# Attention beside a mixture of experts: projections and output products moved to other steps, and three orders on VectorE and ScalarE

## The chip, the cores and the metric

One core of one Trainium2 chip runs the whole program. The metric is the device time of one execution in microseconds (us). A core has five engines that run side by side and meet only at semaphores: TensorE (PE in the rows, its weight loads PEld), VectorE (DVE), ScalarE (ACT), GpSimd (POOL) and SyncE (SP), which issues the transfers.

## The reference

Eight sequences of 512 tokens, 128 wide. The first layer is causal attention with 16 heads of width 64, rotary positions on Q and K, biases, an output product and a residual; the second is a shared gated unit plus one of eight experts for each token. Each layer has a layer norm ahead of it.

```
h = layernorm(x)
q, k, v = h@Wq+bq, split(h@Wkv+bkv)
q, k = rope(q), rope(k)
p = softmax(where(causal, q k^T / 8, -inf))
x = x + (p v) @ Wo + bo
g = layernorm(x)
x = x + geglu_shared(g) + geglu_expert[argmax(g@Wg)](g)
```

## The kernel before

Attention comes first (`attention`), then the experts (`mixture`), which the change doesn't touch. A sequence is a batch b, eight of them; its 16 heads are done four at a time, in groups hg = 0 to 3, and g counts the groups of all batches, 0 to 31. Within a group the causal score blocks of one head fall into three units of 3, 3 and 4 blocks of 128 x 128, so a group has 4 x 3 = 12 steps, t = 0 to 11 (n counts steps over all groups).

The step is a software pipeline written out by hand, in program order on each engine:

- PE (L1048 on): the scores of unit n+3 (`scores`), the transposes of the probabilities of n+1 (`turn_p`), then the step's extra work, then the weighted values of n (`values`).
- ACT (L588 on): the exponentials of n+2 (`exp`), the high fp16 part of the transposed probabilities of n+1 (`pt_high`), then extra work.
- DVE (L797 on): the row maxima of n+3 (`rowmax`), then part of the extra work, the low part of the probabilities of n+1 (`pt_low`), then the rest of it.

So each unit goes PE, DVE, ACT, PE, ACT, DVE, PE, with about one step of room between two engines.

The extra work is in "chunks", PSUM tiles of 128 x 512 in `ps_m`, which has two banks used in turn. The kinds of chunk in a group: `KA`, `KB`, `QA`, `QB` (the halves of the K and Q projections for group g+2), `V01`, `V23` (the V projections for g+1), `OT0`, `OT1` (transposes of the last group's attention output), `WO` (the output product, in two halves of three matmuls each), and in some groups one or two more: `BACK` (group 1, transposes the batch's result back), `LNT` (group 1, transposes the next batch's normalised x), `LN2` and `LG` (group 2, for the second norm and the router). `SLOT_OF` (L50) gives each kind its step; the table also fixes the order of the chunks (`chunks_of`), and with it their banks. `WO` has its first half in the step before its slot. Before a chunk PE waits until the bank's last user, the chunk two places earlier, has been read (`bank_read`).

Who reads a chunk: ACT reads KA, KB (`k_bias`, L542) and QA (`q_bias`, L548), QB is read by DVE (`q_products`, L694), OT by ACT (`ot_copy`) and DVE (`ot_low`), WO by DVE (`accumulate`), LNT by ACT (`xt_high`) and DVE (`xt_low`, L686). V is split in two parts: ACT takes the high part (`v_first`, L555), PE subtracts it in PSUM (`v_rest`, L1027), ACT takes the rest (`v_second`, L561).

POOL turns K and Q by the rotary angles in the order of `group_work` (L459): Q's rotation and its high and low parts, the next batch's norm in group 0 (`norm_rows`, which needs `ln_stats` of DVE), the product of QA (`q_first`), the second norm in group 1, the products of KA and KB, K's rotation and parts. SP copies the parts into `stack`, from which the scores are made.

Of the kernel before, what the change touches and what calls it, by code (L numbers as in the profile page):

```python
# [46 lines left out]

KA, KB, QA, QB, OT0, OT1, V01, V23, WO, BACK, LNT, LN2, LG = range(13)

SLOT_OF = {OT0: 1, OT1: 2, BACK: 3, LN2: 3, QA: 4, KA: 5, KB: 6, WO: 7, LNT: 8, LG: 8, QB: 8, V01: 9, V23: 10}  # L50
FIRST_CHUNKS = 11
EARLY = 6
FILLS = 13
# [2 lines left out]
def chunks_of(hg, last=False):  # L56
# [5 lines left out]
    kinds += {1: [BACK] if last else [BACK, LNT], 2: [LN2, LG]}.get(hg, [])  # L62
    return sorted(kinds, key=lambda k: (SLOT_OF[k], -k))


def chunks_before(hg, kind, last=False):

    return sum(len(chunks_of(i, last)) for i in range(hg)) + chunks_of(hg, last).index(kind)
# [6 lines left out]
def chunk_at(b, hg, kind, last=False):  # L75

    n = chunks_before(hg, kind, last)
    return FIRST_CHUNKS + CHUNKS_PER_BATCH * b + n, (FIRST_CHUNKS + n) % 2
# [13 lines left out]
def attention(nc, ctx, x, wqk, wv, wo, bqk, bv, bo, tables, x_res, xn2, logits, xt2_all, zeros_to, consts, far, w_shared, w_experts):  # L92
# [3 lines left out]
    def sem(name):  # L96
        return ctx.enter_context(nc.semaphore(name))
# [90 lines left out]
    with ExitStack() as pctx:  # L188
# [30 lines left out]
        kbd = sem("kbd")  # L219
# [288 lines left out]
        def _(act):  # L508
# [41 lines left out]
            def v_first(G, c, par, at, first):  # L550
                m, bank = at
                act.wait_ge(chunk, m + 1)
                if not first:
                    act.wait_ge(pvd, STEPS * (G - 1) + 3)
                nc.scalar.activation(v_parts[:, par, 0, 2 * c:2 * c + 2, :].rearrange("p t d -> p (t d)"), ps_m[:, bank, :],  # L555
                                     ACT.Copy, scale=V_DOWN).then_inc(v1, 1)
# [17 lines left out]
            def pt_high(n, j):  # L574
                u = j % NU
                act.wait_ge(turned, n + 4)
                act.wait_ge(pvd, n + 1)
                nc.scalar.copy(pt_hi[u][:, :, :].rearrange("p k q -> p (k q)"),  # L578
                               ps_pt[:, j % 2, 0:len(UNITS[u]) * P]).then_inc(pthi, 1)
# [7 lines left out]
            def batch(b, last):  # L587
                for hg in range(NG):  # L588
                    tail = last and hg == NG - 1
                    G = NG * b + hg + 1  # L590
                    for t in range(STEPS):
                        j = STEPS * hg + t
                        if not (last and j + 2 >= BSTEPS):
                            exp(BSTEPS * b + j + 2, j + 2)
                        if not (last and j + 1 >= BSTEPS):
                            pt_high(BSTEPS * b + j + 1, j + 1)
                        for c in range(2):
                            if t == SLOT_OF[(OT0, OT1)[c]]:
                                ot_copy(c, chunk_at(b, hg, OT0 + c, last))
                        if not tail:  # L600
                            for c in range(2):
                                if t == SLOT_OF[(V01, V23)[c]]:
                                    v_first(G, c, (hg + 1) % 2, chunk_at(b, hg, (V01, V23)[c], last), False)
                                if t == SLOT_OF[(V01, V23)[c]] + 1:
                                    v_second(G, c, (hg + 1) % 2, chunk_at(b, hg, (V01, V23)[c], last))
                        if t == SLOT_OF[QA] and not (last and hg >= NG - 2):
                            q_bias(G + 1, (hg + 2) % NG, chunk_at(b, hg, QA, last))
                        for kind in (KA, KB):
                            if t == SLOT_OF[kind] and not (last and hg >= NG - 2):
                                k_bias(G + 1, kind, (hg + 2) % NG, chunk_at(b, hg, kind, last), False)  # L610
                        if hg == 2 and t == SLOT_OF[LN2]:
                            xt2_copy(b, chunk_at(b, hg, LN2, last))
                        if hg == 1 and not last and t == SLOT_OF[LNT]:
                            xt_high(b + 1, chunk_at(b, hg, LNT, last))
# [33 lines left out]
        def _(dve):  # L648
# [35 lines left out]
            def xt_low(b, bank):  # L684
                dve.wait_ge(xt_h, b + 1)
                nc.vector.tensor_tensor(xt_lo[:, b % 2, :], ps_m[:, bank, :], xt_hi[:, b % 2, :], ALU.subtract).then_inc(xt_l, 1)  # L686
# [100 lines left out]
            def wo_low():  # L787
                dve.wait_ge(woh, 1)
                nc.vector.scalar_tensor_tensor(out=wo_lo[:, :, :], in0=wo_raw, scalar=wo_up, in1=wo_hi[:, :, :],
                                               op0=ALU.mult, op1=ALU.subtract).then_inc(wol, 1)  # L790

            def batch(b, last):
                for hg in range(NG):
                    tail = last and hg == NG - 1
                    g = NG * b + hg
                    for t in range(STEPS):
                        j = STEPS * hg + t  # L797
                        if t == STEPS - 1:
                            normalise(g, 0)
                        if not (last and j + 3 >= BSTEPS):  # L800
                            rowmax(BSTEPS * b + j + 3, j + 3)
                        if t == 0:

                            normalise(g - 1, 1)
                        for c in range(2):
                            if t == SLOT_OF[OT0 + c] + 1:
                                ot_low(g, c, chunk_at(b, hg, OT0 + c, last))
                        if not (last and j + 1 >= BSTEPS):
                            pt_low(BSTEPS * b + j + 1, j + 1)
                        if g == 0 and t == 2:  # L810
                            w_low(4)
                        if g == 0 and t == 4:
                            wo_low()
                        if t == SLOT_OF[QB] and not (last and hg >= NG - 2):
                            q_products(g + 2, 1, (hg + 2) % NG, chunk_at(b, hg, QB, last), False)
                        if t == SLOT_OF[WO]:

                            accumulate((hg + NG - 1) % NG, g, chunk_at(b, hg, WO, last))
                        if hg == 1 and t == SLOT_OF[BACK]:
                            residual(b, chunk_at(b, hg, BACK, last))  # L820
                        if t == STEPS - 2:
                            reciprocals(g, hg % 2)
                        if hg == 1:
                            if t == 4:
                                dve.wait_ge(resd, b + 1)
                                nc.vector.memset(wait_pad[:, :], 0.0)
                                ln_stats(b, b, stats2, mv2, ln2)
                        if hg == 2 and t == SLOT_OF[LG]:
                            take_logits(b, chunk_at(b, hg, LG, last))
                        if hg == 0 and t == 3 and not last:  # L830
                            ln_stats(b + 2, b + 1, stats, mv, ln)
                        if hg == 1 and not last and t == SLOT_OF[LNT]:
                            xt_low(b + 1, chunk_at(b, hg, LNT, last)[1])

            dve.wait_ge(in_x0, 16)
            ln_stats(1, 0, stats, mv, ln)
# [56 lines left out]
        def _(pe):  # L893
# [135 lines left out]
            def issue(kind, g, hg, b, bank):  # L1029
                if kind in (KA, KB, QA, QB):  # L1030
                    if g == 0:
                        pe.wait_ge(wsplit, 4)
                    if hg == 2:
                        pe.wait_ge(xt_l, b + 2)
                    project(kind, g + 2, bank)
                elif kind in (V01, V23):
                    if g == 0:
                        pe.wait_ge(wsplit, 5)
                    project(kind, g + 1, bank)
                elif kind in (OT0, OT1):  # L1040
                    if g == 0:
                        pe.wait_ge(qmul, 4)
                    turn_o(kind - OT0, 2 * g + kind - OT0 + 1, bank)
                elif kind == BACK:
                    pe.wait_ge(added, g + 1)
                    turn_back(bank)
                elif kind == LNT:
                    turn_x(b + 1, xn, ln, bank)  # L1048
                elif kind == LN2:
                    turn_x(b, xn2_t, ln2, bank)  # L1050
                elif kind == LG:
                    router(b, bank)
# [50 lines left out]
            for k in range(2 * NG):  # L1103
                last = nc.tensor.matmul(ps_s[:, 0, 0:1], wo_raw[:, k, :], bv_s[:, k:k + 1], start=(k == 0), stop=(k == 2 * NG - 1))
# [663 lines left out]
```

## Time and profile before

| | us |
|---|---|
| median of 3 runs | 963.93 (963.76 to 964.89) |
| the profiled execution | 963.28, its span 961.5 |
| attention, first step to the last weighted values | about 41 to 733.5 |

| engine | busy us of the span | share |
|---|---|---|
| PE (matmul) | 848.9 | 88% |
| PE weight loads | 650.1 | 68% |
| DVE | 788.3 | 82% |
| ACT | 731.5 | 76% |
| POOL | 758.8 | 79% |

The mean granted TensorE clock is 0.983 of full speed; in the two long stretches of attention, 41 to 403 and 403 to 733, it is at its upper level nearly throughout. In a row of the timeline the first two numbers are start and duration; "idle before" and "<-" name how long the engine stood idle and whose work ended that. A line L is one of kernel.py. All times are us from the start of the span.

### The profile page before, as it was taken

What the parts mean: (1) busy time and instruction counts of PE and PEld (TensorE: products, weight loads), DVE (VectorE), ACT (ScalarE), POOL (GpSimd) and SP (SyncE); (2) the same over time, 40 slices, a digit from 0 to 9 for tenths busy, and PEclk for the clock granted to TensorE, in tenths of its full rate; (3) what the DMA queues carried; (4) which work ended last, traced back from release to release, by engine and by line L of the source; (5) the groups of instructions that cost most, each with busy time, mean ns of one, the idle gap of its engine ahead of it and who ended that gap; (6) DMA issues with size and microseconds to landing.
All of it is one profiled execution on the core that took longest, in us unless ns stands there. A gap on an engine that the chain in (4) does not pass through costs nothing. (4 is left out here: it accounts for less than half of the span.)

```text
span 961.5 us, 25889 instructions
## 1 busy us (share of the span) xinstructions
PE 848.9 (88%) x8697; PEld 650.1 (68%) x8697; DVE 788.3 (82%) x2143; ACT 731.5 (76%) x1926; POOL 758.8 (79%) x464
## 2 busy tenths in 40 slices
PE   3688999998899989989998999899996789999995
PEld 1466766776677767667666767677674567788884
DVE  4898889889989988998899899888996687666663
ACT  3688888889889888888998888889894456544442
POOL 3699889988997998899889889988899087255554
PEclk9899999999999999999999999999998799999998
DMA  8333433353343335433433332343463223233330
GB/s 276 67 67 68 114 82 73 87 120 79 76 98 76 75 85 126 92 68 81 95 67 69 93 82 63 79 116 80 113 193 146 66 66 104 72 40 42 45 45 7
DMA packets 75008, 84.03 MB, mean 87 GB/s; under 512 B 13312, under 2 KB 61440, under 8 KB 74624
## 3 DMA queue, kind: packets, MB, share of 16 engines
q1 hardware_dynamic: 68240, 78.16, 33.3%
q0 software_dynamic: 6640, 4.22, 3.2%
q8 instruction: 73, 1.20, 0.5%
q14 instruction: 55, 0.45, 0.2%
HBM read 18.39 MB, written 11.70 MB: 31 GB/s over the span
## 5 line engine op out<-in xcount | busy, mean ns | idle before, releaser
L569 ACT ACTIVATE probs<-masked,negmax 128x128 f32<-128x128 f32 (+3 forms) x512 | 286.8, 562 | 44.6 <-DVE negmax L736 40.8
L736 DVE CUSTOM_DVE_ANT_0 masked<-ps_s,causal,exp_down 128x128 f32<-128x128 f32 (+3 forms) x512 | 268.4, 543 | 18.8 <-PE ps_s L995 18.2
L744 DVE TENSOR_TENSOR pt_lo<-ps_pt,pt_hi 128x384 f16<-128x384 f32 (+1 forms) x384 | 229.7, 598 | 51.4 <-ACT pt_hi L578 50.2
L578 ACT CAST pt_hi<-ps_pt 128x384 f16<-128x384 f32 (+1 forms) x384 | 194.8, 507 | 21.4 <-PE ps_pt L1004 19.6
L1018 PEld LDWEIGHTS ps_o<-v_parts,pt_hi 128*128 128x128 f16 x2560 | 144.0, 98 | 98.4 <-DVE pt_lo L744 32.0
L995 PE MATMUL ps_s<-stack 128*128 128x128 f16 (+3 forms) x1024 | 203.3, 301 | 5.0 <-DMA stack<-halves 4.8
L1004 PE MATMUL ps_pt<-ident,probs 128*128 128x128 f32 x1280 | 203.0, 273 | 0.0
L1018 PE MATMUL ps_o<-v_parts,pt_hi 128*128 128x64 f16 x2560 | 163.7, 193 | 28.4 <-DVE pt_lo L744 24.5
L1004 PEld LDWEIGHTS ps_pt<-ident,probs 128*128 128x128 f32 x1280 | 160.1, 141 | 38.1 <-ACT probs L569 1.5
L415 POOL TENSOR_TENSOR prod<-k_half,rope 128x1024 f32<-128x1024 f32 x64 | 149.8, 2363 | 21.7 <-ACT k_half L542 12.3
L1018 PE MATMUL ps_o<-v_parts,pt_lo 128*128 128x64 f16 x1280 | 152.4, 193 | 0.0
L430 POOL TENSOR_TENSOR rot<-prod 128x1024 f32<-128x1024 f32 x62 | 146.6, 2365 | 2.4
L1303 POOL DMA_INDIRECT out_dram<-res,rows x39 | 60.9, 1561 | 70.4 <-DVE res L1536 68.0
L1018 PEld LDWEIGHTS ps_o<-v_parts,pt_lo 128*128 128x128 f16 x1280 | 115.8, 98 | 0.0
L569 ACT ACTIVATION_READ_ACCUMULATOR probs<-masked,negmax 128x1 f32 x512 | 99.6, 194 | 0.0
L422 POOL TENSOR_TENSOR prod<-qa_half,rope 128x1024 f32<-128x1024 f32 x30 | 70.9, 2365 | 30.5 <-ACT qa_half L548 30.5
L450 POOL TENSOR_TENSOR halves<-rot,halves 128x1024 f16<-128x1024 f32 x31 | 66.9, 2157 | 2.5
L441 POOL CAST halves<-rot 128x1024 f16<-128x1024 f32 x62 | 65.2, 1051 | 4.0
L445 POOL TENSOR_TENSOR halves<-rot,halves 128x1024 f16<-128x1024 f32 x31 | 66.3, 2137 | 2.5
L995 PEld LDWEIGHTS ps_s<-stack 128*128 128x128 f16 x1024 | 63.8, 98 | 5.9 <-issue 4.8
L1526 DVE TENSOR_TENSOR acts<-ps_h,acts 128x512 f32<-128x512 f32 x39 | 27.0, 692 | 43.6 <-ACT acts L1342 43.6
L1272 POOL DMA_INDIRECT routed<-xn,slot_u x32 | 34.2, 1068 | 34.1 <-DVE slot_u L1464 25.7
(188 smaller groups left out, 1898.0 us busy)
## 6 DMA issues: line engine op xcount, KB each, us to landing
stack<-halves SPq DMA_DIRECT2D x512, 96.0 KB, 2.2
we_raw<-w_experts_dram SPq DMA_DIRECT2D x8, 768.0 KB, 6.5
routed<-zero_row SPq DMA_DIRECT2D x13, 193.5 KB, 3.0
rows<-routed SPq DMA_DIRECT2D x39, 64.5 KB, 1.8
xn<-xn_t SPq DMA_DIRECT2D x9, 256.0 KB, 2.7
xt_all<-xt SPq DMA_DIRECT2D x9, 256.0 KB, 2.7
rope<-rope_dram SPq DMA_DIRECT2D x1, 2048.0 KB, 9.6
xt_raw<-xt_all SPq DMA_DIRECT2D x8, 256.0 KB, 3.1
```

Source lines behind the costliest of these rows:

```text
L415: nc.gpsimd.tensor_tensor(prod[:, 0, ab, :, :], k_half[:, ab:ab + 1, :].broadcast_to([P, 2, SEQ]), rope[:, 0, ab, :, :], ALU.mult).then_in ...
L422: nc.gpsimd.tensor_tensor(prod[:, 1, 0, :, :], qa_half[:, :].unsqueeze(1).broadcast_to([P, 2, SEQ]), rope[:, 1, 0, :, :], ALU.mult).then_i ...
L430: nc.gpsimd.tensor_tensor(rot[:, kq, :, :], prod[:, kq, 0, :, :], prod[:, kq, 1, :, :], ALU.add).then_inc(radd, 1)
L445: nc.gpsimd.tensor_tensor(halves[G % 2][:, :, 3, :], rot[:, 0, :, :], halves[G % 2][:, :, 0, :], ALU.subtract).then_inc(rlo, 1)
L450: nc.gpsimd.tensor_tensor(halves[G % 2][:, :, 2, :], rot[:, 1, :, :], halves[G % 2][:, :, 1, :], ALU.subtract).then_inc(rlo, 1)
L569: last = nc.scalar.activation(probs[u][:, cols], masked[u][:, cols], ACT.Exp, bias=negmax[:, par, i, h:h + 1], scale=-1.0, accum_out=rowsu ...
L578: nc.scalar.copy(pt_hi[u][:, :, :].rearrange("p k q -> p (k q)"), ps_pt[:, j % 2, 0:len(UNITS[u]) * P]).then_inc(pthi, 1)
L736: last = nc.vector.tensor_tensor_reduce(out=masked[u][:, cols], in0=ps_s[:, j % 2, cols], in1=causal[:, SEQ - P * (i + 1):], scale=exp_dow ...
L744: nc.vector.tensor_tensor(pt_lo[u][:, :, :].rearrange("p k q -> p (k q)"), ps_pt[:, j % 2, 0:len(UNITS[u]) * P], pt_hi[u][:, :, :].rearran ...
L995: last = nc.tensor.matmul(ps_s[:, j % 2, cols], st[:, part, q0:q0 + P], st[:, 0, 0:w], start=(part == 1), stop=(part == 2))
L1004: last = nc.tensor.transpose(ps_pt[:, j % 2, k * P:(k + 1) * P], probs[u][:, k * P:(k + 1) * P], ident[:, :])
L1018: last = nc.tensor.matmul(out, pt[:, blk, :], v_parts[:, par, v, k, h * DHEAD:(h + 1) * DHEAD], start=(k == 0 and pt is pt_hi[u] and v == ...
```

## The change

`SLOT_OF` is rewritten:

| step | before | after |
|---|---|---|
| 0 | | QA |
| 1, 2 | OT0, OT1 | OT0, OT1 |
| 3 | BACK or LN2 | BACK or LN2 |
| 4 | QA | KA |
| 5 | KA | KB |
| 6 | KB, WO first half | QB |
| 7 | WO second half | LNT or LG, WO first half |
| 8 | QB, LNT or LG | WO second half |
| 9, 10 | V01, V23 | V01, V23 |

Three orders change besides. On ACT in step 10, `v_first` of V23 now stands ahead of `v_second` of V01. On DVE, `xt_low` stands ahead of `q_products` and `accumulate` within its step, and the statistics of the next batch (`ln_stats` in group 0) go from step 3 to step 1. Two start-up waits of PE are adapted for the first group.

```diff
-SLOT_OF = {OT0: 1, OT1: 2, BACK: 3, LN2: 3, QA: 4, KA: 5, KB: 6, WO: 7, LNT: 8, LG: 8, QB: 8, V01: 9, V23: 10}
+SLOT_OF = {QA: 0, OT0: 1, OT1: 2, BACK: 3, LN2: 3, KA: 4, KB: 5, QB: 6, LNT: 7, LG: 7, WO: 8, V01: 9, V23: 10}
...
                             for c in range(2):
                                 if t == SLOT_OF[(V01, V23)[c]]:
                                     v_first(G, c, (hg + 1) % 2, chunk_at(b, hg, (V01, V23)[c], last), False)
+                            for c in range(2):
                                 if t == SLOT_OF[(V01, V23)[c]] + 1:
                                     v_second(G, c, (hg + 1) % 2, chunk_at(b, hg, (V01, V23)[c], last))
...
+                        if hg == 1 and not last and t == SLOT_OF[LNT]:
+                            xt_low(b + 1, chunk_at(b, hg, LNT, last)[1])
                         if t == SLOT_OF[QB] and not (last and hg >= NG - 2):
                             q_products(g + 2, 1, (hg + 2) % NG, chunk_at(b, hg, QB, last), False)
...
-                        if hg == 0 and t == 3 and not last:
+                        if hg == 0 and t == 1 and not last:
                             ln_stats(b + 2, b + 1, stats, mv, ln)
-                        if hg == 1 and not last and t == SLOT_OF[LNT]:
-                            xt_low(b + 1, chunk_at(b, hg, LNT, last)[1])
...
                     if g == 0:
                         pe.wait_ge(wsplit, 4)
+                        if kind == QA:
+                            pe.wait_ge(kbd, 4)
...
-                    if g == 0:
+                    if g == 0 and kind == OT0:
                         pe.wait_ge(qmul, 4)
```

## Rows read from the trace of the kernel before

**Rows 1.** Busy time by engine in the four groups of batch 3; columns as headed.
```profile
core 0: us, PE busy (x) PEld busy (x) DVE busy (x) ACT busy (x) POOL busy (x), PEclk, DMA share, GB/s
305.70:327.10 21.40, 19.62 (x234) 14.57 (x232) 19.58 (x61) 19.07 (x54) 18.15 (x12) 1.00 0.38 85
327.10:350.23 23.13, 20.58 (x242) 15.45 (x240) 20.98 (x64) 19.63 (x55) 22.20 (x15) 1.00 0.35 77
350.23:372.17 21.94, 20.80 (x246) 15.95 (x244) 19.00 (x53) 19.37 (x55) 21.25 (x11) 1.00 0.43 103
372.17:392.89 20.72, 19.45 (x234) 14.66 (x232) 18.60 (x52) 19.00 (x54) 17.06 (x10) 1.00 0.41 93
sum 87.19, PE 80.45 PEld 60.63 DVE 78.16 ACT 77.07 POOL 78.65; mean PE 20.11 PEld 15.16 DVE 19.54 ACT 19.27 POOL 19.66
```

**Rows 2.** Timeline of ACT, group 3; start, duration, operation, idle before and its releaser.
```profile
379.25 0.68 ACT L548 ACTIVATE qa_half<-ps_m,bqk_s 128x512 f32<-128x512 f32 x1
...
382.15 0.47 ACT L578 CAST pt_hi<-ps_pt 128x384 f16<-128x384 f32 x1
...
385.85 0.48 ACT L578 CAST pt_hi<-ps_pt 128x384 f16<-128x384 f32 x1 [0.48 <-PE ps_pt L1004]
...
386.79 0.72 ACT L569 ACTIVATE probs<-masked,negmax 128x512 f32<-128x512 f32 x1 [0.46 <-DVE negmax L736]
...
389.12 0.40 ACT L569 ACTIVATE probs<-masked,negmax 128x128 f32<-128x128 f32 x1 [0.37 <-DVE negmax L736]
```

**Rows 3.** Timeline of DVE, group 3, steps 6 to 9.
```profile
382.65 0.56 DVE L744 TENSOR_TENSOR pt_lo<-ps_pt,pt_hi 128x384 f16<-128x384 f32 x1 [0.35 <-ACT pt_hi L578]
...
383.75 0.62 DVE L736 CUSTOM_DVE_ANT_0 masked<-ps_s,causal,exp_down 128x384 f32<-128x384 f32 x1 [0.54 <-PE ps_s L995]
...
384.80 0.69 DVE L744 TENSOR_TENSOR pt_lo<-ps_pt,pt_hi 128x512 f16<-128x512 f32 x1 [0.43 <-ACT pt_hi L578]
...
387.14 1.28 DVE L694 SCALAR_TENSOR_TENSOR prod<-ps_m,bqk_s,rope 128x1024 f32<-128x1024 f32 x1
...
388.33 0.34 DVE L736 CUSTOM_DVE_ANT_0 masked<-ps_s,causal,exp_down 128x128 f32<-128x128 f32 x1
```

**Rows 4.** Timeline of PE, group 3, steps 8, 9 and 11.
```profile
386.30 0.22 PE L1018 MATMUL ps_o<-v_parts,pt_hi 128*128 128x64 f16 x2
...
387.96 0.22 PE L1018 MATMUL ps_o<-v_parts,pt_hi 128*128 128x64 f16 x2
...
391.62 0.39 PE L1027 MATMUL ps_m<-v_parts,neg_up 128*128 128x512 f16 x1 [0.57 <-ACT v_parts L555]
```

**Rows 5.** Timeline of DVE, group 0, statistics behind step 3.
```profile
312.40 0.86 DVE L661 BATCH_NORM_STATS2 stats<-x_res 128x6 f32<-128x128 f32 x4
...
313.60 0.58 DVE L736 CUSTOM_DVE_ANT_0 masked<-ps_s,causal,exp_down 128x384 f32<-128x384 f32 x1
```

**Rows 6.** Timeline of ACT, group 0, the exponential behind them.
```profile
314.23 0.61 ACT L569 ACTIVATE probs<-masked,negmax 128x384 f32<-128x384 f32 x1 [0.73 <-DVE negmax L736]
```

**Rows 7.** Timeline of PE, groups 1 and 2, steps 8 and 9.
```profile
342.13 0.39 PE L899 MATMUL ps_m<-xt_hi,wqk_hi 128*128 128x512 f16 x1 [0.72 <-DVE acc L774]
...
343.14 0.49 PE L995 MATMUL ps_s<-stack 128*128 128x128 f16 x4
...
345.06 0.28 PE L899 MATMUL ps_m<-wv_hi,xt_hi 128*128 128x256 f16 x1 [1.10 <-DVE xt_lo L686]
...
363.90 0.96 PE L961 MATMUL ps_m<-wg_s,xt 128*128 128x8 f32 x8
...
367.00 0.28 PE L899 MATMUL ps_m<-wv_hi,xt_hi 128*128 128x256 f16 x1 [0.47 <-DVE logits L681]
```

**Rows 8.** Timeline of POOL, groups 0, 1 and 3: its waits, and Q's low half.
```profile
313.77 0.20 POOL L380 TENSOR_SCALAR veps<-mv 128x4 f32<-128x4 f32 x1 [2.57 <-DVE mv L665]
...
333.72 2.14 POOL L450 TENSOR_TENSOR halves<-rot,halves 128x1024 f16<-128x1024 f32 x1
...
380.01 2.37 POOL L422 TENSOR_TENSOR prod<-qa_half,rope 128x1024 f32<-128x1024 f32 x1 [3.29 <-ACT qa_half L548]
```

## The prediction

> **What bounds the kernel now.** I read the busy time of each engine in the four groups of one batch first; the cut is made at the exponential that opens a group on ACT. Groups 0 to 3 take 21.40, 23.13, 21.94 and 20.72 us, 87.2 a batch [rows 1]. No engine fills them: of the 87.2, DVE is busy 78.2, ACT 77.1, POOL 78.7, and PE's matmuls cover 80.5. So no engine's total sets the period. A chain does that changes engines several times in a group, and a change of order is worth what it takes out of that chain. The timelines of group 3, the plainest one, show it [rows 2 to 4]:
>
> - From the opening of the group to step 6, ACT is hardly ever idle; it reaches the high part of step 6 at 382.15.
> - Steps 6 to 8 hold four chunk halves of PE (KB, two of WO, QB). Behind them ACT stands idle 0.48 and 0.46, DVE 0.35, 0.54 and 0.43. The chain is on PE there; the weighted values of step 8 start at 386.30, those of step 9 at 387.96.
> - In step 8 DVE does the products of QB, 387.14 to 388.33, and only then the maxima of step 9, on which ACT waits 0.37, until 389.12. From there ACT works without a gap to the end of the group, though PE waits 0.57 on `v_first` in step 11.
>
> An instruction holds its engine some 0.08 less than its printed duration, as 1.28 printed and 1.19 to the next start show [rows 3]. I use this below: 0.47 for 0.56, 0.54 for 0.62, 0.60 for 0.69. An extraction on ACT is 0.68 printed [rows 2], taken as 0.59.
>
> **Group 3 after the change.** (a) ACT's stretch up to step 6 held two extractions of projections (QA, KA); now it holds three (QA in step 0, KA, KB). That is 0.59 more on the engine that sets the pace there, and 0.06 of handoffs: step 6's high part at 382.80 in place of 382.15. PE pays nothing for the QA product in step 0, since it has a wait there for V's second part, and the moves of KA, KB and QB only bring them forward.
> (b) Then DVE has a chain: low part 0.47, products of QB 1.19, maxima of step 7 0.54, low part of step 8 0.60. It starts at 382.80 + 0.47 (the high part's printed length) + 0.03 = 383.30, passes 385.51 and ends at 386.11 by engine occupancy, 386.20 as printed; PE's weighted values of step 8 follow 0.14 later, at 386.34. Before it was 386.30 [rows 4]. So taking the double load off PE in step 6 gives nothing here: ACT's extra extraction and DVE's earlier products take its place. The gaps of ACT in steps 7 and 8 (0.48 and 0.46 before) come back as one of some 0.9.
> (c) PE's way to the weighted values of step 9 is the same, so 388.00 for 387.96. But DVE has in step 8 the sum of WO (0.60) and no longer the products of 1.19, and does the maxima of step 9 in time: ACT's exponential there starts when `v_first` lets it go, at 388.69 in place of 389.12. That is 0.43.
> (d) From 389.12 ACT has the same work up to the next group, without a gap, so nearly all of it stays: 0.37, and group 3 takes 20.35.
>
> **The order of V on ACT.** It ends PE's wait of 0.57 in step 11, but PE isn't the chain there, ACT is (d). I take 0; the bounds are -0.1 and +0.57, the latter if PE were.
>
> **The statistics.** They hold DVE 313.60 - 312.40 = 1.20 us [rows 5]. Behind step 3 they made ACT wait 0.73 [rows 6], and group 0 is 21.40 - 20.72 = 0.68 longer than group 3. Behind step 1 they stand right ahead of the maxima of step 2 and the low part of step 3, for which PE and ACT already wait a little; I find no cover and charge 1.19. Group 0: 20.35 + 1.19 = 21.54, 0.14 more than before. POOL gets its means two steps sooner and loses a wait of 2.57 [rows 8], but nobody waits for POOL.
>
> **The order of x, and a new wait.** In group 1 before, PE waits 0.72 on `accumulate` and 1.10 on `xt_low` [rows 7], both late because of the second norm's statistics on DVE. V01 now comes two steps after LNT, so the wait on `xt_low` goes. In its place: with LNT or LG between QB and WO in the order of banks, WO's bank is QB's, so in groups 1 and 2 the first half of WO waits for `q_products`, one step back. On PE the weighted values of step 7, then the scores of step 11, queue behind that wait, and DVE and ACT for these. In group 1 the residual and the statistics make the chain of (b) 1.15 late, so the products end at 386.20 (as printed), WO starts at 386.28 where in group 3 it starts at 383.99, and 2.26 is left of it at step 9. Group 1: 20.35 + 2.26 = 22.61 against 23.13, a gain of 0.52. In group 2 the copy of LN2 on ACT makes the products 0.34 late and they end at 385.39; PE, after a router of 0.81 (0.96 printed, [rows 7]), stands before WO until 385.49. 1.47 is left at step 9: 21.82 against 21.94, a gain of 0.12 (before, group 2 paid for a router behind the WO and a wait of 0.47). Bounds for the wait: nothing, if the products came in time, gives groups 1 and 2 another 1.0 and 0.6; 1.5 and 1.1 more loss if they were a whole step (about 1.7) late and PE could make none of it good.
>
> **The sum.** A batch: 0.37 + 0.12 + 0.52 - 0.14 = 0.87. Seven batches 6.1; the first group of all, where DVE also has start-up work, is taken like the others (within 0.5). The last batch has no statistics of x, no LNT, and no projections in its last two groups: 0.37 + 0.25 = 0.6. Together 6.7. What lies before 41 and after 733.5 keeps its length. 963.28 - 6.7 = 956.6 for the profiled execution; the median was 0.65 above that, so 957.2.
>
> **How far it could go.** POOL's waits in the batch are 2.57, 3.29 and one of 0.3, of 87.2 us [rows 1, 8]; so POOL alone needs 81 a batch, and no order of the other engines gives more than 6.2 x 7 = 43 us. It isn't reached: in group 1, Q's low part ends at 335.86, and the scores that read its first head are in step 9, at 343.14 [rows 7, 8].
>
> **Rivals.**
> *The double step is paid back whole.* If the chain of steps 6 to 8 stays on PE, or the gaps of ACT and DVE there close, each of the 30 groups with projections gains one set of three matmuls, 0.65: 30 x 0.65 = 19.5, 944.4. For it: the gaps of rows 2 and 3 all stand behind the double load. Against: (a) and (b), where ACT and DVE are later by just this much.
> *The same time.* PE is not what is full. Of the four engines that compute, PE's weight loads are the least busy, 60.6 of 87.2 (70%), against DVE's 90% and ACT's 88% [rows 1]; the work of DVE and ACT isn't reduced by one instruction, and what (c) gains is given back elsewhere in the group. Then 963.9. The Trainium skill, in "Perfetto Trace Analysis", section Identifying the Most-Contended Engine, says that the share of weight loads and not that of matmuls tells how loaded TensorE is, and that the engine with the highest occupancy is the one to improve; by that rule VectorE is it, and an edit that spreads TensorE's work leaves the time at 963.9. The rows speak for it in (b) and against it in steps 6 to 8, where DVE itself waits three times.
> *Slower: the new wait before WO.* It stands in 14 groups (1 and 2 of seven batches; the last batch has no such order). Each us by which `q_products` ends later than I have it costs 14 us. The gain of 6.7 is gone at 0.48 us. For it: DVE is the fullest engine in group 1 (20.98 of 23.13), and its chain holds rowmax, low part and products one behind another. At 0.8 us: 957.2 + 11.2 = 968.4.
> That an edit does nothing is so for the V order above, at no price.
>
> **How the numbers follow.** My forecast has 0.57, 951 to 962 by its own bounds (the V order and the waits either way by some 0.7 a batch); the double step paid back 0.14; the same time 0.13; slower 0.16. The likeliest is 957.2. The range reaches halfway into the outer rivals, 945 to 967. A measurement of this kernel tells 0.2%, 1.9 us, from no change. Faster than that: 0.57 less a little at its upper end, and the 0.14: 0.69. Same 0.14, slower 0.17.
>
> **What would show it.** The period of group 3 is 20.35; ACT's idle time in steps 7 and 8 is one wait of about 0.9 on the maxima, behind `q_products`, and the wait of 0.37 in step 9 is gone. Group 0 is longer by 1.2 than group 3, not by 0.7. In groups 1 and 2 PE waits 1.0 and 0.7 before WO on the products of QB, and no longer on `xt_low`. PE's wait in step 11 is gone while ACT keeps working through. POOL's waits move to the products of K. I am wrong if group 3 falls below 20.1 (then ACT wasn't the chain up to step 6) or if group 0 doesn't grow (then the statistics found a cover in step 1), and wrong to the other side if the waits before WO exceed 1.5.

## The result, and the profile after

The changed kernel takes 950.44 us (median of 4 runs, 949.71 to 951.07) against 964.34 for the kernel before beside it; the ratio is 0.9861, with an interval of 0.9848 to 0.9873. So it is 13.9 us faster, where 6.7 were forecast. The profiled execution has a span of 947.9 us against 961.5.

Busy time by engine in the four groups of batch 3 of the kernel after, cut as in [rows 1] at the exponential that opens a group:

```profile
core 0: us, PE busy (x) PEld busy (x) DVE busy (x) ACT busy (x) POOL busy (x), PEclk, DMA share, GB/s
301.27:322.62 21.35, 19.45 (x234) 14.56 (x233) 19.68 (x61) 18.95 (x55) 19.77 (x13) 1.00 0.38 85
322.62:345.09 22.47, 20.82 (x242) 15.34 (x241) 21.00 (x64) 19.78 (x56) 19.46 (x14) 1.00 0.36 80
345.09:366.58 21.49, 21.00 (x246) 15.93 (x245) 18.99 (x53) 19.40 (x56) 21.12 (x11) 1.00 0.42 96
366.58:386.75 20.17, 19.43 (x234) 14.54 (x233) 18.54 (x52) 18.85 (x54) 18.25 (x10) 1.00 0.44 104
sum 85.48, PE 80.70 PEld 60.38 DVE 78.20 ACT 76.98 POOL 78.60; mean PE 20.18 PEld 15.09 DVE 19.55 ACT 19.24 POOL 19.65
```

Every engine is as busy as before, to 0.3 us in a batch; only the idle time has shrunk, by 1.71 us. The groups stand so:

| group | before | forecast | after | forecast surplus over group 3 | measured surplus |
|---|---|---|---|---|---|
| 0 | 21.40 | 21.54 | 21.35 | 1.19 | 1.18 |
| 1 | 23.13 | 22.61 | 22.47 | 2.26 | 2.30 |
| 2 | 21.94 | 21.82 | 21.49 | 1.47 | 1.32 |
| 3 | 20.72 | 20.35 | 20.17 | | |

Timeline of ACT in group 3 after, the answers to [rows 2]: step 6's high part, the exponential of step 8 behind the products of QB, that of step 9, that of step 10, and the one that opens the next group.

```profile
377.13 0.47 ACT L578 CAST pt_hi<-ps_pt 128x384 f16<-128x384 f32 x1
...
379.95 0.62 ACT L569 ACTIVATE probs<-masked,negmax 128x384 f32<-128x384 f32 x1 [0.84 <-DVE negmax L737]
...
381.22 0.72 ACT L569 ACTIVATE probs<-masked,negmax 128x512 f32<-128x512 f32 x1 [0.20 <-DVE negmax L737]
...
383.00 0.39 ACT L569 ACTIVATE probs<-masked,negmax 128x128 f32<-128x128 f32 x1
...
386.75 0.74 ACT L569 ACTIVATE probs<-masked,negmax 128x512 f32<-128x512 f32 x1
```

Timeline of DVE there, the answers to [rows 3]:

```profile
377.64 0.56 DVE L745 TENSOR_TENSOR pt_lo<-ps_pt,pt_hi 128x384 f16<-128x384 f32 x1 [0.35 <-ACT pt_hi L578]
378.11 1.27 DVE L695 SCALAR_TENSOR_TENSOR prod<-ps_m,bqk_s,rope 128x1024 f32<-128x1024 f32 x1
379.30 0.61 DVE L737 CUSTOM_DVE_ANT_0 masked<-ps_s,causal,exp_down 128x384 f32<-128x384 f32 x1
...
382.17 0.34 DVE L737 CUSTOM_DVE_ANT_0 masked<-ps_s,causal,exp_down 128x128 f32<-128x128 f32 x1
```

The products stand at 378.11, in step 6. The maxima behind them keep ACT waiting 0.84, and the next ones 0.20; these take the place of the two gaps of 0.48 and 0.46. The maxima of step 9 start at 382.17, behind the low part and the sum of WO alone, with no products between, and the exponential at 383.00 has no wait where it had 0.37. From there ACT takes 386.75 - 383.00 = 3.75 us to the next group; before, 3.78.

What PE waits for in groups 1 and 2 after, before the first half of WO (to [rows 7]):

```profile
336.65 0.39 PE L900 MATMUL ps_m<-ot_hi,wo_hi 128*128 128x512 f16 x1 [0.89 <-DVE prod L695]
...
358.13 0.39 PE L900 MATMUL ps_m<-ot_hi,wo_hi 128*128 128x512 f16 x1 [0.16 <-DVE prod L695]
```

The new wait is there and the one on `xt_low` (1.10) is gone. In group 2 it is shorter than the 0.7 I had: the router holds PE nearly until the products are done.

The statistics in group 0 (to [rows 5, 6]), on DVE, and ACT's exponentials behind them:

```profile
305.04 0.86 DVE L662 BATCH_NORM_STATS2 stats<-x_res 128x6 f32<-128x128 f32 x4
...
306.24 0.72 DVE L737 CUSTOM_DVE_ANT_0 masked<-ps_s,causal,exp_down 128x512 f32<-128x512 f32 x1
```

```profile
307.00 0.72 ACT L569 ACTIVATE probs<-masked,negmax 128x512 f32<-128x512 f32 x1 [0.65 <-DVE negmax L737]
...
308.74 0.40 ACT L569 ACTIVATE probs<-masked,negmax 128x128 f32<-128x128 f32 x1 [0.56 <-DVE negmax L737]
```

306.24 - 305.04 = 1.20 on DVE, and ACT stands 0.65 + 0.56 = 1.21 behind it: no cover. POOL's wait for them is 0.8 where it was 2.57 [rows 8], and POOL now waits 1.55 for the K half in group 3 in place of 3.29 for Q's.

**Where the 13.6 us of the spans went.** From the opening of the first group to that of the last, 12.2: in six batches 1.71 each (10.3), 1.0 in the first batch (whose group 0 is 24.49 against 23.84, longer, and the other three shorter), 0.85 in the last. The last group gives 0.3 back, 17.2 against 16.9; as it takes 16.2 in stats_at_3 and xt_order_undone below, which have the same code there, this isn't the order of the work either. And 1.8 lie behind the last weighted values, where no line of the code is changed. Before, PE's granted clock fell to its lower level (1.2 GHz) at 733.6, just as the last values ended: it is 1.00 of full speed to 733.5 and 0.50 from 734. After, it fell at 730.0, 8.3 us behind the last values, when PE had done nothing for 2 us. Transposes and output product at the end of attention, and the transposes of the result, before:

```profile
733.96 1.94 PE L970 MATMUL ps_m<-ident,o_sb 128*128 128x128 f32 x8 [0.45 <-DVE o_sb L755]
...
738.14 0.63 PE L901 MATMUL ps_m<-ot_hi,wo_lo 128*128 128x512 f16 x1
...
740.83 0.66 PE L982 MATMUL ps_m<-ident,acc 128*128 128x128 f32 x4 [0.78 <-DVE acc L777]
```

and after:

```profile
722.14 1.23 PE L971 MATMUL ps_m<-ident,o_sb 128*128 128x128 f32 x8 [0.45 <-DVE o_sb L756]
...
725.21 0.38 PE L902 MATMUL ps_m<-ot_hi,wo_lo 128*128 128x512 f16 x1
...
727.02 0.66 PE L983 MATMUL ps_m<-ident,acc 128*128 128x128 f32 x4 [0.78 <-DVE acc L778]
```

The transposes of the result start 7.3 us behind the last values (733.5) before and 5.3 us behind them (721.7) after, so these 2.0 come from when the clock happened to fall, and not from the order of the work. From the last values to the end of the program it is 228.0 before and 226.2 after. In the runs below it is 227.6 to 229.6, in some of them with a clock that fell as late as here (slots_only: 5.3 us to the same transposes, and 228.1 in all); so this part also varies for reasons that I haven't found.

### The profile page after: what moved, and what is told of

Its sections match the earlier page's. It is cut to its first block and busy times, and to the rows that moved or that the text cites. A ratio compares the mean times of both kernels' runs of the same rounds, so it can differ in the third digit from the quotient of the medians.

```text
span 947.9 us, 25889 instructions
## 1 busy us (share of the span) xinstructions
PE 848.0 (89%) x8697; PEld 647.4 (68%) x8697; DVE 789.3 (83%) x2143; ACT 730.8 (77%) x1926; POOL 758.5 (80%) x464
## 3 DMA queue, kind: packets, MB, share of 16 engines
q1 hardware_dynamic: 68240, 78.16, 33.7%
## 5 line engine op out<-in xcount | busy, mean ns | idle before, releaser
L569 ACT ACTIVATE probs<-masked,negmax 128x128 f32<-128x128 f32 (+3 forms) x512 | 289.8, 570 | 50.6 <-DVE negmax L737 47.2
L1019 PEld LDWEIGHTS ps_o<-v_parts,pt_hi 128*128 128x128 f16 x2560 | 140.8, 98 | 116.6 <-DVE pt_lo L745 53.9
L578 ACT CAST pt_hi<-ps_pt 128x384 f16<-128x384 f32 (+1 forms) x384 | 197.5, 514 | 18.5 <-PE ps_pt L1005 17.6
L569 ACT ACTIVATION_READ_ACCUMULATOR probs<-masked,negmax 128x1 f32 x512 | 103.6, 202 | 0.0
```

The lines of the kernel that those rows point to most:

```text
L569: last = nc.scalar.activation(probs[u][:, cols], masked[u][:, cols], ACT.Exp, bias=negmax[:, par, i, h:h + 1], scale=-1.0, accum_out=rowsu ...
L1019: last = nc.tensor.matmul(out, pt[:, blk, :], v_parts[:, par, v, k, h * DHEAD:(h + 1) * DHEAD], start=(k == 0 and pt is pt_hi[u] and v == ...
```

## The experiments

The theory: the chain is on ScalarE up to step 6, on VectorE through the products of QB, and on ScalarE again from step 9; the gain is the products' leaving step 8, and the three orders are worth little or less than nothing. Rival: the spread of TensorE's load, or the orders, carry it. The periods of groups, read from each trace, repeat to 0.02 us in the six batches between the first and the last (one group of both_norms_at_5 apart); they are the sharper measure, above all where a kernel has a single run. The whole change has 21.35, 22.47, 21.49 and 20.17 in groups 0 to 3.

### The parts of the change

**slots_only**: the table of steps alone.

```diff
-                            for c in range(2):
                                 if t == SLOT_OF[(V01, V23)[c]] + 1:
...
-                        if hg == 0 and t == 1 and not last:
+                        if hg == 0 and t == 3 and not last:
                             ln_stats(b + 2, b + 1, stats, mv, ln)
+                        if hg == 1 and not last and t == SLOT_OF[LNT]:
+                            xt_low(b + 1, chunk_at(b, hg, LNT, last)[1])
```

> The new table of steps alone; V, x and statistics keep their old orders. Theory (the gain is the products of QB leaving VectorE's step 8, and the three orders are worth little): group 3 stays at 20.18 us as with the whole change, groups 1 and 2 too, group 0 is some 0.35 shorter than the 21.35 of the whole change since the statistics find a cover of about that size behind step 3. In all 948 us, 2 below the whole change. Rival (the orders carry half of the gain, since the table alone was forecast at 6.7 us): groups near 20.35 or above, 955 to 957 us.

Measured 948.34 us (4 runs), ratio 0.9829 [0.9812, 0.9845]; groups 20.96, 22.53, 21.55, 20.23. The table carries the whole gain, since it is 2 us below the whole change; that the orders carry half of it falls with this.

**v_order_undone**: the whole change less V's order.

```diff
-                            for c in range(2):
                                 if t == SLOT_OF[(V01, V23)[c]] + 1:
                                     v_second(G, c, (hg + 1) % 2, chunk_at(b, hg, (V01, V23)[c], last))
```

> The whole change with V's order on ScalarE as before. Theory (ScalarE works through in steps 9 to 11, TensorE isn't the chain there): TensorE's wait of about 0.5 us in step 11 comes back and every group keeps its period within 0.1 us; 950 us. Rival (TensorE is the chain there): 0.5 us in each of 31 groups, 965 us.

952.87 us (one run); groups 21.41, 22.52, 21.55, 20.23, 0.05 to 0.06 more each. So V's order is worth 0.055 us a group, 1.7 us in 31 groups. TensorE's wait came back, at 0.16 and not 0.5:

```profile
386.77 0.39 PE L1027 MATMUL ps_m<-v_parts,neg_up 128*128 128x512 f16 x1 [0.16 <-ACT v_parts L555]
```

**stats_at_3**: the whole change with `t == 3` for the statistics.

```diff
-                        if hg == 0 and t == 1 and not last:
+                        if hg == 0 and t == 3 and not last:
```

> The whole change with the statistics of the next batch behind step 3 again. Theory: VectorE has a little cover at steps 4 and 5 and none at step 2, so group 0 falls from 21.35 to about 21.0 us, the others stay; 948 us. POOL's wait on the means returns and nobody waits for POOL. Rival (POOL's earlier start is what the move buys): groups 0 to 2 grow, 952 us or more.

947.18 us (one run), group 0 20.93 and the rest as they were; the very first group is 22.90 and not 24.49. As forecast: the move costs 0.42 in each group 0, and 1.6 in the first group, 4.1 us in all. POOL's earlier start bought nothing.

**xt_order_undone**: `xt_low` at the end of the step.

```diff
-                        if hg == 1 and not last and t == SLOT_OF[LNT]:
-                            xt_low(b + 1, chunk_at(b, hg, LNT, last)[1])
...
                             ln_stats(b + 2, b + 1, stats, mv, ln)
+                        if hg == 1 and not last and t == SLOT_OF[LNT]:
+                            xt_low(b + 1, chunk_at(b, hg, LNT, last)[1])
```

> The whole change with xt_low at the end of its step again. Theory: in step 7 neither the products of QB nor the sum of WO stand beside it any more, so the order decides nothing: group 1 stays at 22.47 us, 950 us. Rival (the order is what took the wait on xt_low away): group 1 grows by 0.6 us, 954 us.

951.63 us (one run), groups 21.36, 22.48, 21.50, 20.18: nothing in any group. (Its first group opens 1.3 us later than that of the whole change, 42.75 against 41.46, which is most of the difference in time.)

**before_v_order**: the kernel before with V's order alone.

```diff
+                            for c in range(2):
                                 if t == SLOT_OF[(V01, V23)[c]] + 1:
                                     v_second(G, c, (hg + 1) % 2, chunk_at(b, hg, (V01, V23)[c], last))
```

> The kernel before, with V's order on ScalarE alone changed. Theory (TensorE's wait of 0.57 in step 11 stands beside a ScalarE that never stops): the wait goes from TensorE and every group keeps its period within 0.06; 963 us. Rival (in the old table TensorE was the chain there): 0.4 us less in each group, 951 us, nearly the whole measured gain by itself.

964.11 us (one run), groups 21.40, 23.06, 21.92, 20.77. PE's wait of 0.57 on `v_first` is gone, and its wait on DVE at the opening of the next group is 0.72 where it was 0.46:

```profile
393.66 0.22 PE L1019 MATMUL ps_o<-v_parts,pt_hi 128*128 128x64 f16 x2 [0.72 <-DVE pt_lo L745]
```

A batch takes 87.15 against 87.19. In the old table the removed wait is worth nothing, as it stood on an engine beside the chain.

### Spread of TensorE's load, or place of VectorE's

**qa_ka_at_4**: QA back beside KA, a double load in step 4.

```diff
-SLOT_OF = {QA: 0, OT0: 1, OT1: 2, BACK: 3, LN2: 3, KA: 4, KB: 5, QB: 6, LNT: 7, LG: 7, WO: 8, V01: 9, V23: 10}
+SLOT_OF = {OT0: 1, OT1: 2, BACK: 3, LN2: 3, QA: 4, KA: 4, KB: 5, QB: 6, LNT: 7, LG: 7, WO: 8, V01: 9, V23: 10}
```

> The whole change with QA back in step 4, beside KA: a double load of TensorE in step 4, and no chunk in step 0. Theory (up to step 6 the chain is on ScalarE, which has as many extractions as before; TensorE has room): the double load holds the scores and transposes up by 0.65 us where there is about 0.25 of room, so each of the 30 groups with projections is 0.3 to 0.45 longer; 962 us. Rival A (a double load costs its whole 0.65 wherever it stands): group 3 20.83, 970 us. Rival B (ScalarE hides it): group 3 20.18 or less, 950 us.

950.59 us (one run), groups 21.39, 22.08, 21.60, 20.23. My own number failed (0.3 to 0.45), rival B is nearest: the double load costs group 3 0.05. The six matmuls stand back to back from 372.50, the last starting at 373.58. VectorE waits 0.40 for the scores behind them, but ScalarE waits for nothing until the same 0.84 behind the products of QB:

```profile
374.70 0.75 DVE L737 CUSTOM_DVE_ANT_0 masked<-ps_s,causal,exp_down 128x512 f32<-128x512 f32 x1 [0.40 <-PE ps_s L996]
```

```profile
379.78 0.61 ACT L569 ACTIVATE probs<-masked,negmax 128x384 f32<-128x384 f32 x1 [0.84 <-DVE negmax L737]
```

So the spread to one chunk a step, by itself, is worth almost nothing at this place. It is step 4, where the chain is on ScalarE; no run has a double load in step 6 with VectorE's products left there, so what the spread is worth in step 6 isn't measured by itself. Group 1 is even 0.39 shorter. Its wait before WO on the products is 0.52 where it was 0.89; why the products come sooner there I haven't traced.

**products_at_8**: LNT and LG in step 6 (below), and the products of QB on VectorE in step 8, while TensorE makes QB in step 6.

```diff
-                        if t == SLOT_OF[QB] and not (last and hg >= NG - 2):
+                        if t == 8 and not (last and hg >= NG - 2):
```

> As lnt_lg_at_6, with the products of QB on VectorE in step 8 as before the change, though TensorE makes QB in step 6. It is the one kernel where the load of TensorE is spread and VectorE's is not. Theory (the gain in group 3 comes from the products leaving step 8, not from the spread): group 3 goes back up to 20.6 us or more, with ScalarE's wait of 0.4 before the exponential of step 9. Rival (the spread is what gains): group 3 stays at 20.18.

970.88 us (one run), groups 22.22, 22.77, 22.04, 21.05. With TensorE's load spread all the same, group 3 is 0.87 above the 20.18 of lnt_lg_at_6 and even above the 20.72 of the kernel before. The size is right, the wait isn't the one I named:

```profile
392.03 0.28 PE L900 MATMUL ps_m<-wv_hi,xt_hi 128*128 128x256 f16 x1 [0.70 <-DVE prod L695]
```

```profile
392.90 0.60 ACT L555 ACTIVATE v_parts<-ps_m 128x512 f16<-128x512 f32 x1 [1.05 <-PE ps_m L902]
```

V01 takes the bank of QB here, so PE waits 0.70 for the products one step back and ACT 1.05 for V01. The sum of WO stands in step 8 too. This kernel shows that the products are too late in step 8; how much of it is the bank and how much the maxima behind them it doesn't tell.

**products_at_7**: both_norms_at_5 (below) with the products in step 7.

```diff
-                        if t == SLOT_OF[QB] and not (last and hg >= NG - 2):
+                        if t == 7 and not (last and hg >= NG - 2):
```

> As both_norms_at_5, with VectorE's products of QB in step 7, where it has no other extra work. Theory (a chunk's work on VectorE costs by the room of its step: ScalarE waits 0.84 us in step 8 behind the products of step 6, and in step 8 the products cost 0.9): the wait of 0.84 goes, but the maxima of step 8 are then late for ScalarE's exponential of step 9, which has only 0.2 of room; group 3 between 19.9 and 20.4 us, 930 to 940 us. Rival (step 6 is as good as step 8 is bad, and step 7 lies half way): group 3 20.6, 949 us.

952.74 us (4 runs), ratio 0.9890 [0.9874, 0.9907]; groups 20.65, 22.64, 21.63, 20.65. My own number (19.9 to 20.4) failed, the rival has it: step 6 gives 20.18, step 7 20.65, step 8 21.05. With the products in step 7 next to nothing is left of group 3's gain (20.72 before), though TensorE's load is as spread as in the whole change. The wait of 0.84 doesn't go, it moves on and grows, and this time no bank is in it:

```profile
380.70 0.72 ACT L569 ACTIVATE probs<-masked,negmax 128x512 f32<-128x512 f32 x1 [1.05 <-DVE negmax L750]
```

My reading is that the later the products stand, the less of their delay is made good before ScalarE's dense stretch from step 9 on. The same products are made in all three kernels, and TensorE makes QB in step 6.

### The new wait in groups 1 and 2

**lnt_lg_at_6**: WO's bank is no longer QB's.

```diff
-SLOT_OF = {QA: 0, OT0: 1, OT1: 2, BACK: 3, LN2: 3, KA: 4, KB: 5, QB: 6, LNT: 7, LG: 7, WO: 8, V01: 9, V23: 10}
+SLOT_OF = {QA: 0, OT0: 1, OT1: 2, BACK: 3, LN2: 3, KA: 4, KB: 5, LNT: 6, LG: 6, QB: 6, WO: 8, V01: 9, V23: 10}
```

> The whole change with LNT and LG in step 6, ahead of QB, so that WO's bank is theirs and not QB's. Theory (in groups 1 and 2 the first half of WO waits for the products of QB, and this wait sets the period): the wait goes, group 2 falls from 21.49 to 20.4 us (what is left of its surplus over group 3 is the copy of LN2 and the router), group 1 from 22.47 to about 21.5 (the second norm's statistics stay on VectorE); 937 us. Rival (VectorE is full in group 1 anyway, the wait is only where it shows): groups 1 and 2 within 0.2 of what they were, 949 us.

950.31 us (one run), groups 21.36, 22.00, 21.79, 20.18. A miss, against 937 us: group 1 is 0.47 shorter and group 2 0.30 longer than with the whole change. WO now waits for the readers of LNT and LG, also on VectorE and also one step back:

```profile
336.49 0.39 PE L900 MATMUL ps_m<-ot_hi,wo_hi 128*128 128x512 f16 x1 [0.76 <-DVE xt_lo L687]
...
358.38 0.39 PE L900 MATMUL ps_m<-ot_hi,wo_hi 128*128 128x512 f16 x1 [0.45 <-DVE logits L682]
```

In step 6 the copy of the logits stands behind the products of QB. I had moved the wait from one reader to another behind it.

**lnt_lg_at_5**: one step earlier still; WO's bank is KB's, read by ScalarE.

```diff
-SLOT_OF = {QA: 0, OT0: 1, OT1: 2, BACK: 3, LN2: 3, KA: 4, KB: 5, QB: 6, LNT: 7, LG: 7, WO: 8, V01: 9, V23: 10}
+SLOT_OF = {QA: 0, OT0: 1, OT1: 2, BACK: 3, LN2: 3, KA: 4, KB: 5, LNT: 5, LG: 5, QB: 6, WO: 8, V01: 9, V23: 10}
```

> The whole change with LNT and LG in step 5, ahead of KB; WO's bank is now KB's, read by ScalarE in step 5. With LNT and LG in step 6 WO waited for their readers in place of QB's. Theory (a wait for a reader one step back is what lengthens groups 1 and 2): PE's wait before WO goes, group 2 falls from 21.49 to 20.6 or less, group 1 from 22.47 to 21.4; 943 us. Rival (VectorE's and ScalarE's added work in those groups, the norm's statistics, the residual and the copy, is what costs, and the wait is only where it shows): group 1 stays above 22.0 and group 2 above 21.3.

945.41 us (one run), groups 21.36, 22.22, 21.17, 20.19. Between the two: group 2 is 0.32 shorter than with the whole change (21.17 against 21.49), group 1 0.25. The wait before WO is gone in both; in group 1 QB now waits for `xt_low`:

```profile
332.69 0.39 PE L900 MATMUL ps_m<-xt_hi,wqk_hi 128*128 128x512 f16 x1 [1.25 <-DVE xt_lo L687]
```

So of the surplus of 1.3 of group 2, about 0.3 goes with the wait; the other 1.0 stays, and that it is the router and the copy of LN2 is argued, not measured. In group 1 the added chunk found a late reader in each of the three tables tried, and most of the 2.3 isn't the wait before WO as such.

### VectorE's statistics in its gaps, and a faster kernel

**stats_spread**: on lnt_lg_at_6, the next batch's statistics two tiles at a time where VectorE waits in group 3 (0.46 and 0.55), closed in group 0's step 1 (`ln_part` and `ln_close` are `ln_stats` cut in two).

```diff
+                        if hg == 3 and b < BATCH - 2 and t in (1, 10):
+                            ln_part(b + 3, b + 2, stats, ln, 0 if t == 1 else 2, 2 if t == 1 else 4)
+                        if hg == 0 and t == 1 and 0 < b < BATCH - 1:
+                            ln_close(b + 1, stats, mv, ln)
                         if not (last and j + 1 >= BSTEPS):
                             pt_low(BSTEPS * b + j + 1, j + 1)
...
-                        if hg == 0 and t == 1 and not last:
+                        if hg == 0 and t == 3 and b == 0:
                             ln_stats(b + 2, b + 1, stats, mv, ln)
```

> As lnt_lg_at_6, and the statistics of the next batch are taken two tiles at a time in steps 1 and 10 of group 3, ahead of the low parts for which VectorE waits there (gaps of 0.46 and 0.55 us), and closed in step 1 of group 0. Theory (they cost 1.17 us in group 0 only because they stand whole in VectorE's chain): group 0 falls from 21.35 to 20.2 to 20.3, group 3 grows by less than 0.1; 7 us below lnt_lg_at_6. Rival (VectorE's work counts wherever it stands): the sum of groups 0 and 3 stays.

943.01 us (one run), groups 20.18, 22.00, 21.78, 20.19, 7.3 us below lnt_lg_at_6 (950.31). The 1.18 of group 0 are gone whole and group 3 pays 0.01, with DVE busy 19.35 in it and not 18.54:

```profile
299.40:319.58 20.18, 19.45 (x234) 14.54 (x233) 18.84 (x57) 18.86 (x54) 19.33 (x13) 1.00 0.40 90
...
363.36:383.55 20.19, 19.46 (x234) 14.55 (x233) 19.35 (x56) 18.87 (x55) 18.46 (x10) 1.00 0.46 107
```

**both_norms_at_5**: lnt_lg_at_5 and the spread, and the second norm's statistics in steps 9 to 11 of group 1, with POOL's second norm behind its K parts.

```diff
+                        if hg == 1 and t == 9:
+                            dve.wait_ge(resd, b + 1)
+                            ln_part(b, b, stats2, ln2, 0, 1)
+                        if hg == 1 and t == 10:
+                            ln_part(b, b, stats2, ln2, 1, 4)
...
-                        if hg == 1:
-                            if t == 4:
-                                dve.wait_ge(resd, b + 1)
-                                nc.vector.memset(wait_pad[:, :], 0.0)
-                                ln_stats(b, b, stats2, mv2, ln2)
+                        if hg == 1 and t == STEPS - 1:
+                            ln_close(b, stats2, mv2, ln2)
```

> As lnt_lg_at_5, with the statistics of the next batch spread over VectorE's gaps in group 3 as in stats_spread, and those of the second norm moved from step 4 of group 1 to its steps 9 to 11, with POOL's second norm behind its K parts. Theory (statistics cost only where they stand in VectorE's part of the chain; from step 9 on the chain is on ScalarE): group 0 20.18, group 1 falls by about 1 us to 20.5, groups 2 and 3 unchanged; about 82 us a batch, 925 us. That is near POOL's own 81 us, so a wait on the stacks of Q and K may appear. Rival (POOL becomes the bound): PE waits for the stacks in step 9 and a batch is 83.5 us or more.

937.00 us (4 runs), ratio 0.9721 [0.9705, 0.9737]: faster than both kernels, by 13.4 us than the change, but not the 925 that I expected. A batch is 83.50; groups 20.19, 21.95, 21.17, 20.19. Groups 0, 2 and 3 are as forecast, group 1 isn't: 0.27 shorter than in lnt_lg_at_5 and not 1. Its PE still waits 0.98 before QB on `xt_low`, though the statistics no longer stand ahead, and the new places of the statistics hold DVE in steps 9 to 11. The number of a batch is that of the rival (83.5 or more), its cause isn't: no wait of PE on the stacks shows in this batch. One shows in group 2 of the next batch, 0.30 us, and that group takes 21.65 in place of 21.17; so POOL and the copies behind it are near. How far the two parts of this edit go against each other in group 1 isn't settled.

## Why the prediction was right, and where it was short

- **(a) ACT up to step 6.** Forecast 382.80 - 372.17 = 10.63 us behind the group's opening, measured 377.13 - 366.58 = 10.55. That is 0.57 more than the 9.98 of before: the extraction's 0.59 is there, the 0.06 of handoffs aren't.
- **(b) VectorE's chain of 1.19 and maxima.** Forecast: weighted values of step 8 at 14.17; they are at 14.06. The one gap of 0.9 on ACT is 0.84 and 0.20. products_at_7 and products_at_8 show that group 3 hangs on the place of these products, and qa_ka_at_4 that a double load of PE in step 4 costs 0.05.
- **(c), (d) step 9 and on.** Exponential forecast at 16.52, measured at 16.42, and 3.75 from there where I had carried 3.83. The wait of 0.37 is gone. The term that was mis-sized is the handoffs, 0.06 and a little more at each change of order: of the 0.18 between 20.35 and 20.17, (a) has 0.08, (b) 0.03, and the way from step 9 to the next group 0.08. In the forecast of the gain this is not small: group 3 was to gain 0.37 and gained 0.55, and the 0.18 enters every group, four times a batch. With 20.17 the period also came near the 20.1 below which I had called the account of ACT wrong.
- **V's order.** Forecast 0 with bounds of -0.1 and 0.57; it is 0.055 a group, 1.7 us.
- **Statistics.** Surplus of group 0 forecast 1.19, measured 1.18. stats_at_3 shows 0.42 of it to be the price of the move in the new table; in the very first group, where DVE also has its start-up work, the move costs 1.6, and I had taken that group like the others, within 0.5.
- **x and the wait before WO.** Surplus of group 1 2.26 against 2.30, of group 2 1.47 against 1.32; there the wait is 0.16 and not 0.7, as PE is held by the router until shortly before the products end. xt_order_undone shows the order of `xt_low` to be worth nothing.
- **The sum.** 6.7 forecast, 13.6 in the traces. Of the 6.9 between, 5.2 are in the first seven batches: 0.85 in a batch (four times 0.17 or 0.18 of handoffs, 0.15 in group 2), less what the first group lost. 1.8 lie behind the last values, which nobody could forecast from the order of the work. The last batch gives 0.5 where 0.6 was forecast. The time of 950.4 lies halfway between my 957.2 and the 944.4 of the double step, a little nearer to the latter: the total alone doesn't tell the two accounts apart, and that it stayed in the range owes something to a range that reached to 945.
- **The rivals.** The double step paid back whole (0.65 a group, 944.4): group 3 gained 0.55, not far from it, but by another way. With the products one step later the spread alone leaves 0.07 of it (products_at_7), and with the spread undone at step 4 the period grows by 0.05. The same time: it fell by 13.9 us, though no engine's work was reduced, as the change also moved VectorE's products, and two gaps of VectorE in [rows 3], 0.54 and 0.43, closed. This rival goes with the rule in the Trainium skill, "Perfetto Trace Analysis", section Identifying the Most-Contended Engine, that the engine with the highest occupancy is the one to optimize. In the batch that engine is GpSimd and not VectorE as I had it, if by little (78.65 and 78.16 us before, 78.60 and 78.20 after), and PE's weight loads are the least busy (60.4). What speaks for the rule is qa_ka_at_4, where spreading TensorE's work alone gave 0.05 in group 3. The slower case didn't come about: the products ended when forecast or sooner, the waits being 0.89 and 0.16.

## What to carry to other kernels

In a software pipeline whose engines are all about 90% busy, follow one unit through the engines and note which of them is the chain in each step. The same statistics of 1.2 us cost 1.18 in the chain and 0.01 in gaps here, whichever engine's total they add to. When chunks share two banks, an entry put between two others changes whose reader a third one waits for; look up the reader's place in its engine's queue, not only the step. And when the new order is worked out, count handoffs only where a row shows them: 0.18 us in each group of seven batches is 5 us, and the whole forecast was 6.7.

## What the runs showed of the hardware

TensorE's clock did not fall at one fixed distance behind the last weighted values: 0.1 us behind them in the trace of before, 8.3 us in that of after. Before, it fell although TensorE had not stood idle for more than 0.76 us at a time in the 6 us ahead of it:

```profile
730.56 0.23 PE L1018 MATMUL ps_o<-v_parts,pt_hi 128*128 128x64 f16 x2 [0.76 <-DVE pt_lo L744]
```

The same eight transposes took 1.94 us at the lower level and 1.23 at the upper one, a matmul of 512 columns 0.63 and 0.38. The part of the program behind attention varied between 226.2 and 229.6 us over the fourteen kernels, which don't differ there; of this the clock's fall accounts for up to 2.0. So single runs of these kernels can differ by 2 us and more for reasons that aren't the order of the work, and the periods of the groups decided here, not the totals.
